# Attention and ternary FFN on one core: q's factors through a transposing transfer, values evacuated by ScalarE

### Which function is being tuned?

```python
xn = _layernorm(x)
# attention on xn
z = _layernorm(xn) * g + b
q, _, v = split(z @ w_in.T + b_in, 3)        # k = q
attn = softmax(einsum("nhld,nhsd->nhls", q, q) / 4)
a = (attn @ v).reshape(N, L, C) @ w_out.T + b_out
# FFN on xn, both weights ternary
h = gelu(xn @ ternary(W1).T + b1)
f = h @ ternary(W2).T + b2
out = x + a + f
```

### Which lines change?

The factors of groups 1 to 7 are multiplied by 2^14, split into two float16 parts by GpSimd, turned by a transposing DMA and added again; VectorE divides by 2^14 where it applies them. TensorE transposes the factors of group 0 only. ScalarE does the first two Gelus of a group before q's first parts, and VectorE makes q's second parts later. ScalarE evacuates the values, without a bias; the values' bias (with the part that b brings through wv) goes through wo into the row that is added to the output. VectorE adds the FFN's first half before it normalises. The loads of heads 1 and 2 move from between groups 3 and 4 to behind groups 5 and 6.

```diff
+            def x_parts_in(g):
+                sp.wait_ge(s_fb, 3 * g + 1)
+                wait(sp, s_fr, g)
+                sp.dma_start_transpose(f_parts[:, :, :].rearrange("p s (t n) -> p (s t) n", n=P),
+                                       f_rep_parts[:, :, :, :].rearrange("p s t n -> p (s t n)")).then_inc(s_fx, 16)
                 sp.wait_ge(s_xs, g)
...
             load_columns(0, 0, L // 2, L // 2, s_ld[0])
-            for h in range(1, ROT):
-                load_head(h, h)
             for g in range(NG // NB, NG):
                 group(g)
+                if g >= NG - ROT and g + 1 < NG:
+                    load_head(g - NG + ROT + 1, g - NG + ROT + 1)
...
             def replicate(g):
                 pool.wait_ge(s_fc, 2 * (g + 1))
-                wait(pool, s_ft, g)
-                pool.tensor_copy(f_rep[:, :, :], f_col[:, g % 2, :].unsqueeze(2).to_broadcast((P, TG, P))).then_inc(s_fp, 1)
+                pool.tensor_tensor(f_big[:, :], f_col[:, g % 2, :], f_times[:, :], ALU.mult).then_inc(s_fb, 1)
...
+                pool.tensor_copy(f_rep_parts[:, 0, :, :], big).then_inc(s_fb, 1)
+                pool.wait_ge(s_fb, 3 * g)
+                pool.tensor_tensor(f_rep_parts[:, 1, :, :], big, f_rep_parts[:, 0, :, :], ALU.subtract).then_inc(s_fb, 1)
+
+            def factor_rows(g):
+                pool.wait_ge(s_fx, 16 * g)
+                pool.wait_ge(s_qf, KC * g)
+                pool.tensor_tensor(f_row[:, :], f_parts[:, 0, :], f_parts[:, 1, :], ALU.add).then_inc(s_fr, 1)
...
+            pool.tensor_copy(bve_rep[:, :, :], bve_col[:, :].unsqueeze(2).to_broadcast((P, KC, P))).then_inc(s_br, 1)
...
+            pool.wait_ge(s_ov, 1)
+            pool.tensor_tensor(bias_row[:, :], bias_row[:, :], ov_row[:, :], ALU.add).then_inc(s_row, 1)
...
             def norm(g):
+                wait(dve, s_vd, 2 * (g - 1))
...
-            def value(g, j):
-
-                dve.wait_ge(s_v, 2 * g + j + 1)
-                for t in range(2):
-                    last = dve.scalar_tensor_tensor(out=v_all[:, g * TG + 2 * j + t, :], in0=pq[j][:, t * C:(t + 1) * C],
-                                                    scalar=f_col[:, g % 2, 2 * j + t:2 * j + t + 1], in1=bvs[:, :],
-                                                    op0=ALU.mult, op1=ALU.add)
-                last.then_inc(s_vd, 1)
...
                 for i in range(KF // 2):
                     if rows:
                         rows((ROWS_AT_LAST if g == NG - 1 else ROWS_AT)[i])
-                    if i == KF // 2 - 1:
-                        value(g, 0)
+                    if g and i == 0:
+                        q_seconds(g)
...
                 stats_of(g + 1)
-                value(g - 1, 1)
+                add_ffn(g - 1, 0)
                 norm(g + 1)
-                for j in range(2):
-                    add_ffn(g - 1, j)
+                add_ffn(g - 1, 1)
+                q_factors(g)
                 stage_second(g + 1)
-                q_split(g)
                 results(g, first_rows if g >= HALF_GROUPS else None)
...
+            def value(g, j):
+                act.wait_ge(s_v, 2 * g + j + 1)
+                act.wait_ge(s_fc, 2 * (g + 1))
+                for t in range(2):
+                    last = act.activation(v_all[:, g * TG + 2 * j + t, :], pq[j][:, t * C:(t + 1) * C], ACT.Identity,
+                                          scale=f_col[:, g % 2, 2 * j + t:2 * j + t + 1])
+                last.then_inc(s_vd, 1)
...
                 for f in range(KF):
                     act.activation(hid[:, f, :], pf[f % 2], ACT.Gelu, scale=1.0 / XS, bias=b1_col[:, f:f + 1]).then_inc(s_g, 1)
+                    if f == 1 and not first:
+                        act.wait_ge(s_q2, KC * g)
+                        act.wait_ge(s_qs, 16 * KC * g)
+                        q_first_parts(g)
...
             for g in range(1, NG):
                 group(g, False)
+                for j in range(2):
+                    value(g, j)
...
-                wait(pe, s_r, step_count(g))
-                factor_transposes(g)
...
+                        for k in range(KC):
+                            mm = pe.matmul(bv_wo, bve_rep[:, k, :], wo[:, k, :], start=(k == 0), stop=(k == KC - 1))
```

More of the change, by code:

```diff
@@ L32 @@
 HTOP = 2.0 ** 14
+FS = 2.0 ** 14
 AHEAD = 2
@@ L95, in attention_ffn @@
         ones = sb("ones", [P, P])
-        col = sb("columns", [P, 3 * KC + KF])
+        col = sb("columns", [P, 4 * KC + KF])
         g_col, b_col, bq_col = (col[:, n * KC:(n + 1) * KC] for n in range(3))
         b1_col = col[:, 3 * KC:3 * KC + KF]
+        bv_col = col[:, 3 * KC + KF:4 * KC + KF]
         row = sb("rows", [P, 4, C])
@@ L111, in attention_ffn @@
         reach_rep = sb("reach_rep", [P, KC, P])
-        b_rep = sb("b_rep", [P, KC, P])
+        bve_rep = sb("bv_replicas", [P, KC, P])
+        bve_col = sb("bv_with_b", [P, KC])
+        ov_row = sb("bv_through_wo", [P, C])
         bound_row = sb("bound_row", [P, C])
@@ L127, in attention_ffn @@
         sbq_col = sb("sigma_bq", [P, KC])
-        bvs = sb("scaled_bv", [P, C])
         bv_abs = sb("bv_abs", [P, C])
@@ L131, in attention_ffn @@
         ready = sb("table_ready", [P, 1])
-        bv_sum = sb("bv_with_b", [P, C])
         vbound_row = sb("v_bound_row", [P, C])
@@ L144, in attention_ffn @@
         f_rep = sb("factor_replicas", [P, TG, P])
+        f_rep_parts = f_rep[:, :, :].rearrange("p t n -> p (t n)").bitcast(F16).rearrange("p (s t n) -> p s t n", s=2, t=TG)
+        f_parts = sb("factor_parts", [P, 2, BANK], F16)
+        f_times = sb("factor_times", [P, TG])
+        f_big = sb("factor_scaled", [P, TG])
         f_row = sb("factor_rows", [P, BANK])
@@ L224, in attention_ffn @@
         pf = [bank(6), bank(7)]
-        bound_q, bound_v, b_wv = pq[0][:, 0:C], pq[0][:, C:2 * C], pq[1][:, 0:C]
+        bound_q, bound_v = pq[0][:, 0:C], pq[0][:, C:2 * C]
         total = [pf[0][:, 0:1], tr_x[0][:, 0:1]]
-        bound_o = tr_x[1][:, 0:C]
-        b_wq, sum_b1 = pq[1][:, C:C + KC], pq[1][:, C + KC:C + KC + 1]
+        bound_o, bv_wo = tr_x[1][:, 0:C], bank(3)[:, 0:C]
+        b_wq, b_wv, sum_b1 = pq[1][:, 0:KC], pq[1][:, KC:2 * KC], pq[1][:, 2 * KC:2 * KC + 1]
         pa = [bank(0, 2), bank(2, 2)]
@@ L272, in attention_ffn @@
         s_ft = sem("factors_transposed")
+        s_fb = sem("factor_parts_staged")
+        s_fx = sem("factor_parts_transposed")
         s_fr = sem("factor_rows")
@@ L306, in attention_ffn @@
         s_ob = sem("out_bound_psum")
+        s_bv = sem("bv_with_b_done")
+        s_br = sem("bv_replicated")
+        s_ov = sem("bv_through_wo_done")
         s_od = sem("out_scale")
@@ L517, in pe_last @@
                 project_last(eng, m)
-        NPC = 5
+        NPC = 6
         block = ctx.enter_context(nc.Block())
@@ L663, in _ @@
         def _(pool):
-            sets = [(expo[:, :, :], -0.5), (vst[:, :, :], 1.0), (unit[:, :], -1.0 / SHIFT), (max_split[:, :, :], 0.0),
+            sets = [(f_times[:, :], FS), (expo[:, :, :], -0.5), (vst[:, :, :], 1.0), (unit[:, :], -1.0 / SHIFT), (max_split[:, :, :], 0.0),
                     (key[0][TILE // 2:TILE, :], SHIFT)]
@@ L676, in replicate @@
                 pool.wait_ge(s_fc, 2 * (g + 1))
-                wait(pool, s_ft, g)
-                pool.tensor_copy(f_rep[:, :, :], f_col[:, g % 2, :].unsqueeze(2).to_broadcast((P, TG, P))).then_inc(s_fp, 1)
+                pool.tensor_tensor(f_big[:, :], f_col[:, g % 2, :], f_times[:, :], ALU.mult).then_inc(s_fb, 1)
+                pool.wait_ge(s_fb, 3 * g - 1 if g else 1)
+                big = f_big[:, :].unsqueeze(2).to_broadcast((P, TG, P))
+                if g == 0:
+                    pool.tensor_copy(f_rep[:, :, :], big).then_inc(s_fp, 1)
+                    return
+                if g == 1:
+                    pool.wait_ge(s_ft, 1)
+                else:
+                    pool.wait_ge(s_fx, 16 * (g - 1))
+                pool.tensor_copy(f_rep_parts[:, 0, :, :], big).then_inc(s_fb, 1)
[5 more added lines that the diff above has]
+                pool.tensor_tensor(f_row[:, :], f_parts[:, 0, :], f_parts[:, 1, :], ALU.add).then_inc(s_fr, 1)
             rsqrt(0)
@@ L683, in _ @@
             pool.tensor_tensor(bias_row[:, :], bo_row, b2_row, ALU.add).then_inc(s_row, 1)
+            pool.wait_ge(s_bv, 1)
+            pool.tensor_copy(bve_rep[:, :, :], bve_col[:, :].unsqueeze(2).to_broadcast((P, KC, P))).then_inc(s_br, 1)
             for g in range(1, NG):
@@ L686, in _ @@
                 replicate(g)
+                factor_rows(g)
             def add_bias(g):
@@ L718, in _ @@
             pool.wait_ge(s_row, 17)
+            pool.wait_ge(s_ov, 1)
+            pool.tensor_tensor(bias_row[:, :], bias_row[:, :], ov_row[:, :], ALU.add).then_inc(s_row, 1)
+            pool.wait_ge(s_row, 18)
             for g in range(NG):
@@ L791, in norm @@
                 dve.wait_ge(s_fc, 2 * g + 1)
-                wait(dve, s_fp, g - 1)
+                if g == 2:
```

(68 more changed lines are left out.)

### Where does the old version spend its time?

One profiled execution on the slowest core, in us unless ns is written; L12 is line 12 of the kernel. 1 busy time (PEld: TensorE's weight loads), 2 busy tenths in 40 slices (PEclk: granted clock), 3 DMA queues, 4 the chain that ended last, 5 costly groups with the idle time before them and its releaser, 6 DMA issues.

```text
span 1395.1 us, 32041 instructions
## 1 busy us (share of the span) xinstructions
PE 1363.0 (98%) x13294; PEld 460.6 (33%) x13294; DVE 1326.7 (95%) x1389; ACT 1235.5 (89%) x2237; POOL 141.0 (10%) x351
## 2 busy tenths in 40 slices
PE   7899999999999999999999999999999999999999
PEld 5656643222222222222222222222222222222244
DVE  6898899999999999999999999999999999999935
ACT  5564639999999999999999999899999999999975
POOL 2101043000000000000000000000222200002200
PEclk8999999999999999999999999999999999999999
DMA  6226100101010101111110111001112111112122
GB/s 239 58 69 92 50 18 2 33 33 33 32 33 33 33 33 34 33 33 32 34 33 33 33 31 35 27 28 43 56 57 56 62 33 35 32 35 63 40 78 110
DMA packets 48475, 65.40 MB, mean 47 GB/s; under 512 B 25952, under 2 KB 31488, under 8 KB 48074
## 3 DMA queue, kind: packets, MB, share of 16 engines
q1 hardware_dynamic: 47754, 61.72, 14.8%
q10 hardware_dynamic: 576, 1.65, 0.3%
HBM read 41.29 MB, written 16.77 MB: 42 GB/s over the span
## 4 chain that ended last, share of the span: by engine, by line
PE 46%; DVE 41%; issue 8%; DMA 2%; ACT 2%; POOL 1%; ACTq 0%; SPq 0%; DVEq 0%; POOLq 0%
DVE part_max L911 39%; PE ps L393 20%; PE ps L407 12%; PE ps L363 8%; PE ps L484 2%; ACT w L1122 1%; PE ps L465 1%; DMA rows<-in_rows 1%; POOL rstd L673 1%; PE ps L454 1%; PE ps L1234 1%; DMA max_rows<-max_split 1%; DVE xn L788 1%; PE ps L1145 1%; PE ps L494 0%
## 5 line engine op out<-in xcount | busy, mean ns | idle before, releaser
L1122 ACT ACTIVATE w<-ps 128x512 f32<-128x512 f32 x2048 | 1109.8, 596 | 67.5 <-PE ps L407 18.3
L911 DVE TENSOR_REDUCE part_max<-ps 128x1 f32<-128x1024 f32 x1024 | 1161.4, 1210 | 4.4 <-PE ps L363 4.0
L393 PE MATMUL ps<-w,v_ones 128*32 128x256 f32 (+1 forms) x7688 | 628.0, 398 | 0.6 <-DVE resid L832 0.3
L407 PE MATMUL ps<-qry,key 50*128 50x512 f16 x1984 | 399.0, 387 | 8.5 <-ACT w L1122 7.3
L363 PE MATMUL ps<-qry,key 48*128 48x512 f16 x2048 | 394.4, 381 | 4.9 <-DVE part_max L911 4.7
L393 PEld LDWEIGHTS ps<-w,v_ones 128*32 128x32 f32 x7688 | 151.5, 108 | 315.7 <-issue 163.1
L407 PEld LDWEIGHTS ps<-qry,key 50*128 50x128 f16 x1984 | 98.0, 92 | 431.6 <-ACT w L1122 412.5
L363 PEld LDWEIGHTS ps<-qry,key 48*128 48x128 f16 x2048 | 100.1, 94 | 80.4 <-DVE part_max L911 15.4
L697 POOL COPY v_ones<-v_all 128x128 f32<-128x128 f32 x64 | 18.6, 291 | 752.7 <-PE ps L393 752.7
L1234 PE MATMUL ps<-x_parts,w_ternary 128*128 128x512 f16 x256 | 62.1, 381 | 2.5 <-ACT hidden L1091 2.1
L1145 PE MATMUL ps<-w_ternary,w 128*128 128x256 f16 x448 | 51.5, 273 | 1.1 <-DVE w L903 0.9
(11 more groups left out here) (153 smaller groups left out, 484.6 us busy)
## 6 DMA issues: line engine op xcount, KB each, us to landing
key<-q_parts SPq DMA_DIRECT2D x62, 128.0 KB
qry<-q_parts SPq DMA_DIRECT2D x62, 128.0 KB
o_heads<-o_evacuated SPq DMA_DIRECT2D x31, 256.0 KB, 9.7
key<-q_parts SPq DMA_DIRECT2D x66, 64.0 KB
qry<-q_parts SPq DMA_DIRECT2D x66, 64.0 KB
resid<-in_x SPq DMA_DIRECT2D x8, 512.0 KB, 13.4
q_parts<-q_split SPq DMA_DIRECT2D x16, 256.0 KB, 2.4
out<-resid SPq DMA_DIRECT2D x7, 512.0 KB, 3.9
```

Source lines behind the costliest of these rows:

```text
L393: mm = eng.matmul(pv[32 * c:32 * c + 2 * D, c0:c1], vst[:, kb, :], prob[kb % 2][:, c * BANK + c0:c * BANK + c1], start=(kb == 0), stop=(kb ...
L407: eng.matmul(ring_bank(v, i, False), key[v][r:r + KROWS, kb * P:(kb + 1) * P], qry[v][r:r + KROWS, c * BANK:(c + 1) * BANK], start=True, s ...
L911: dve.tensor_reduce(part_max[h % 2][:, blk, side:side + 1], pa[a % 2], AX.X, ALU.max).then_inc(s_r, 1)
L1122: act.activation(prob[kb % 2][:, c * BANK:(c + 1) * BANK], ring_bank(k, i, last), ACT.Exp, scale=exp_scale).then_inc(s_e, 1)
```

### What were the times without the change?

| | |
|---|---|
| median of three runs | 1395.59 us (1395.57 to 1396.86) |
| the profiled execution's own time | 1396.88 us |
| its span in the profile | 1395.1 us |
| TensorE (PE) busy | 1363.0 us, 98% |
| VectorE (DVE) busy | 1326.7 us, 95% |
| ScalarE (ACT) busy | 1235.5 us, 89% |
| GpSimd (POOL) busy | 141.0 us, 10% |
| mean granted TensorE clock | 0.994 |

### What was predicted before the run?

TensorE was taken to bound the eight groups, VectorE only the part behind the last group. The terms 4.5 + 2 + 1.6 = 8.1 us off 1395.6 us gave 1387.5 us, range 1383.5 to 1392.5 us.

### Did it help?

The edit hardly moved the run time (-0.37%).

| | before | after |
|---|---|---|
| median of six runs | 1395.55 us (1393.67 to 1396.86) | 1390.10 us (1389.26 to 1390.91) |
| ratio, 95% interval | | 0.9963 (0.9953 to 0.9973) |
| the profiled execution's own time, its span | 1396.88 us, 1395.1 us | 1389.26 us, 1387.4 us |
| TensorE, VectorE, ScalarE busy | 1363.0, 1326.7, 1235.5 us | 1358.9, 1315.5, 1242.7 us |

Where they came off is read at two points that both traces have: TensorE's first product of q in a group, and VectorE's last FFN addition, behind which only the heads are left.

What follows compares the result with a forecast made beforehand.

Steps and rivals of the forecast that it cites:

- Transposes: Groups 1 to 7, TensorE: removing the four transposes gains 0.65 us of a group, 4.5 us in all.
- Gelus ahead of q's parts: Seven groups, ScalarE's order: first hidden banks are freed sooner, perhaps 0.3 us in each group, 2 us in all.
- Evacuations behind the last group: Behind the last group, where VectorE bounds: two value evacuations of 0.79 us leave its chain, 1.6 us gained.
- The transfer is hidden: Each group's transposing transfer of the factors should cost nothing: they are known some 17 us before they are wanted.
- the start nearly cancels: Start of the kernel: together with the two products of the value bias with wo, it nearly cancels.
- The way to the other side: Seven groups: ScalarE delays a Gelu TensorE waits for, about 1.3 us net each, some 5 us, 1400 us; slower: 0.05.

### Why was the prediction right in the time, and wrong in one of its three terms?

The change made the kernel 5.45 us faster, from 1395.55 to 1390.10 us; 1387.5 us (1383.5 to 1392.5) were forecast, 8.1 us of gain in three terms.

**The main cause.** TensorE bounds the groups, and the work and the waiting that left its program there were gained: 3.78 us between the q products of groups 1 and 7. The four transposes are 2.6 us of them, six times 0.44 us. The other 1.1 us are mostly shorter waits for a Gelu in groups 1 and 2: from one q product to the next it was 21.31 us and 21.74 us there and is 20.46 us and 20.88 us, while a later group went from 21.41 us to 20.89 us. With the transposes put back on TensorE alone the kernel took 1393.24 us, 3.1 us more. Behind the last group VectorE bounds, and there 1.82 us were gained, mainly by ScalarE's evacuation of the values. With VectorE evacuating all values the kernel took 1394.43 us; with ScalarE doing only those of the last group it took 1391.41 us. VectorE's relief gained nothing in the middle groups: they lie 20.89 us apart whichever engine evacuates.

**Transposes, 4.5 us forecast: right in kind, too high.** A group was priced at 0.65 us, from a row of 0.60 us and a gap of 0.24 us ahead of it. But the 0.24 us stands in the row of the weight load, which overlaps products, and the 0.60 us is the length that the row shows for pipelined work. What the order loses is the distance of starts: in the kernel before the next product started 0.44 us behind the transposes (103.59 to 104.03 us), and the product ahead of them lost nothing against the changed kernel (1.73 and 1.74 us to what follows it). Seven times 0.44 us is 3.1 us, of which six lie between the q products.

```profile
101.86 1.90 PE L1234 MATMUL ps<-x_parts,w_ternary 128*128 128x512 f16 x8
...
104.03 1.47 PE L1165 MATMUL ps<-wv_parts,x_parts 128*128 128x256 f16 x12
```

That the kernel with the transposes put back lost 3.1 us too is a coincidence. Its trace lost 4.52 us between the q products, since in the new order of the other engines the transposes also wait 0.36 us of a group for a row maximum of VectorE that holds their bank, and it won 1.18 us at the start.

**Gelus ahead of q's parts, 2 us forecast: this is the step that failed.** The reasoning was that 0.38 us of waiting for the first Gelu stood in one group of the kernel before, so perhaps 0.3 us in each of seven. With q's parts put back ahead of the Gelus the kernel took 1390.26 us, against 1390.10 us: the reordering gained nothing. The 0.38 us stood ahead of the weight load; in a middle group TensorE's products lost only about 0.15 us by it (from q to the third block of hidden products, 5.32 us before and 5.17 us after), in group 2 it was 0.49 us. These waits did get shorter, and that is most of the 1.1 us above, but not by ScalarE's order: in a middle group the 5.17 us stay with q's parts put back, and also with the transposes and VectorE's evacuations put back as well. So it came with the rest of the change (the order on VectorE, the bias through wo, the later loads), most likely since VectorE now applies q's factors ahead of x's second part; that was not tried alone.

**Evacuations behind the last group, 1.6 us forecast: measured 1.82 us, by a way that was only half seen, and near the forecast partly by luck.** Two pairs of evacuations of 0.79 us stood in VectorE's chain, 1.57 us. While they ran TensorE had nothing to do. Its first product behind that gap, before and after, with the idle time in front of it:

```profile
200.01 0.39 PE L363 MATMUL ps<-qry,key 48*128 48x512 f16 x2 [2.19 <-DVE part_max L911]
195.37 0.39 PE L375 MATMUL ps<-qry,key 48*128 48x512 f16 x2 [1.33 <-DVE part_max L944]
```

Before the change its granted clock fell to 0.50, 1.2 of 2.4 GHz, about 1 us after its products had started again. The stretches of the kernel before show it (the stretch, its length, busy us and count of PE, PEld, DVE, ACT and POOL, then the granted clock, the DMA share and GB/s; 0.82 is the mean of a stretch in which the clock changed):

```profile
198.00:200.00 2.00, 0.00 (x0) 0.00 (x0) 2.00 (x5) 0.00 (x0) 1.92 (x5) 1.00 0.07 16
200.00:202.00 2.00, 1.99 (x13) 1.01 (x14) 2.00 (x2) 0.00 (x0) 2.00 (x4) 0.82 0.02 4
202.00:204.00 2.00, 2.00 (x10) 0.91 (x9) 1.73 (x3) 0.00 (x0) 2.00 (x4) 0.50 0.04 8
```

VectorE waited for it behind, 0.27 and 0.43 us:

```profile
203.62 1.23 DVE L911 TENSOR_REDUCE part_max<-ps 128x1 f32<-128x1024 f32 x1 [0.27 <-PE ps L363]
205.27 2.35 DVE L911 TENSOR_REDUCE part_max<-ps 128x1 f32<-128x1024 f32 x2 [0.43 <-PE ps L363]
```

The seven row maxima behind the evacuations took 8.79 us with these waits and take 7.92 us without, 0.87 us more gained. Against the 1.57 and 0.87 us stand 0.63 us that VectorE loses earlier in the last group: it now makes q's second parts behind a row maximum for which it waits 1.33 us (0.34 and 0.18 us of waits before). After the change TensorE idled 1.33 us at the gap and stayed at 1.00:

```profile
194.00:196.00 2.00, 0.67 (x6) 0.38 (x6) 2.00 (x3) 0.57 (x1) 1.80 (x6) 1.00 0.00 0
196.00:198.00 2.00, 2.00 (x16) 0.96 (x15) 2.00 (x3) 0.00 (x0) 1.96 (x3) 1.00 0.08 16
```

In the changed kernel with VectorE's evacuations put back, idling was 2.90 us and the clock cost more: in its trace the stretch from q of group 7 to the last FFN addition was 3.53 us longer than in the changed kernel. Twelve products of TensorE whose result nobody uses, put into the gap, kept the clock at 1.00 and gave back 1.96 us of these (33.41 to 31.45 us). By the times the two kernels, 1394.43 and 1392.37 us on two chips, can't be told apart for certain, since the intervals of their ratios overlap; this rests on the traces. The Trainium skill, TensorE: Matmul & The Clock Gate, section "What's actually happening", describes a gate that halves the array's clock when the engine has been idle and lets it go again with work. The rows above agree with it, 0.50 being the only level below 1.00 that lasted.

**The transfer is hidden, the start is not free.** It was argued that the transfer has 17 us, and that the start nearly cancels. In a middle group it is issued at 112.99 us and GpSimd adds the parts at 116.14 us, for factors that VectorE first applies at 132.63 us. In group 1 it isn't free. With the transposes back on TensorE the q product of group 1 starts at 46.76 us, with the transfer at 47.94 us. The start did cancel, to 0.07 us, but for another reason than the one given: the transfer cost 1.2 us, and about as much was won since VectorE no longer evacuates group 0's values, as q of group 1 starts 0.8 to 1.3 us later in the three kernels where it does. Why the transfer costs there is in the timeline of the changed kernel (start us, us, engine):

```profile
37.14 1.15 POOL L710 TENSOR_TENSOR factor_rows<-factor_parts 128x512 f32<-128x512 f16 x1 [3.27 <-DMA factor_parts<-factor_replicas]
37.15 5.81 DVE L936 SCALAR_TENSOR_TENSOR w<-hidden,hidden_scale,w 128x1024 f16<-128x1024 f32 x4
```

Four hidden parts take 5.81 us, where they take 4.87 us with the transposes on TensorE; one of them takes 2,222 ns and not 1,270 ns. It began with GpSimd's addition of 1.15 us, while x's next parts waited behind VectorE. The step before it shows the same: an operation of VectorE on two SBUF inputs that overlapped GpSimd's split of the factors took 3.01 us, and 2.35 us with the transposes on TensorE. The Trainium skill, SBUF — State Buffer, section "SBUF: two separate sides", has GpSimd and a VectorE operation with two SBUF inputs take turns on a shared pair of ports, each holding it for the whole instruction. The trace agrees: 2,222 less 1,270 ns is 0.95 us, the most of GpSimd's 1.15 us.

**The way to the other side** (ScalarE delays a Gelu that TensorE waits for, 1400 us) did not come: there is no such wait in the middle groups of the changed kernel, and two of 0.4 us in group 1, where one of 1.5 us stood before. Its sum doesn't come out either: 1.3 us net in each of seven groups is 9 us, not some 5 us.

### What carries over to other kernels?

Find the bound of each stretch by the distance between the same instruction in neighbouring groups, and price what leaves a pipelined engine by the distance of starts, not by the length of its row; then ask what it waits for in the new order, which here nearly doubled the price. A wait seen once is not a gain until it is known what else would end it: undo one part at a time, and then all of them, as here the reordering on one engine was worth nothing, since the rest of the change had already removed the wait. Where VectorE bounds and TensorE waits for it, a short evacuation can cost twice its length (3.53 us for 1.57 us in one trace), since TensorE's clock can fall to half behind the gap; two of sixteen pairs of evacuations held all that could be won behind the last group.

### What did the runs show of the hardware?

- After TensorE stood still for 2.19 us (before) and 2.90 us (VectorE's evacuations put back), its granted clock went to 0.50, for about 3 and 7 us; where it stood still for 1.33 us (after) it stayed at 1.00. The length of the gap didn't set the length of the fall: with all three parts put back TensorE also stood still for 2.90 us, and the clock was low for about 3 us. Twelve products with no use in the gap kept it at 1.00.
- A VectorE operation of two SBUF inputs that began together with a GpSimd addition took 2,222 ns in place of 1,270 ns; one that overlapped GpSimd's split of the factors took 3.01 us in place of 2.35 us.
- ScalarE and VectorE evacuate 128x256 float32 from PSUM with a factor in nearly the same time, 467 and 475 ns.
- A transposing transfer of the factors took 3.1 to 3.6 us from issue to landing, and none of it showed in the middle groups.
